# A fused attention and mixture-of-experts block: three score banks, and the output product of four pairs as one job

**Trace summary.** How to read it: one execution, slowest core, us unless ns; L and a number is a source line. 1 busy time by engine, 2 the same in 40 slices (tenths; PEclk the granted TensorE clock), 3 DMA queues, 4 the chain that set the end, 5 groups by cost and what they waited for, 6 DMA issues and landing times.

```text
span 501.7 us, 10753 instructions
## 1 busy us (share of the span) xinstructions
PE 432.2 (86%) x2809; PEld 312.1 (62%) x2809; DVE 371.9 (74%) x1417; ACT 358.1 (71%) x1096; POOL 321.3 (64%) x496
## 2 busy tenths in 40 slices
PE   3855373999998899998998999999999899989985
PEld 3745242766676666665776676666667566757663
DVE  5695242655651897898889789888978987997884
ACT  3351261656665987987997898799789789879864
POOL 3747578920001689688968958896796987787150
PEclk9999666999999999999999999999999999999999
DMA  8961012122221000001001000000100000010010
GB/s 232 321 215 47 26 42 68 54 71 79 74 66 42 1 3 22 1 13 32 3 1 28 17 1 24 21 3 2 35 9 2 22 24 2 1 42 2 2 43 12
DMA packets 29739, 21.37 MB, mean 43 GB/s; under 512 B 3528, under 2 KB 27376, under 8 KB 29552
## 3 DMA queue, kind: packets, MB, share of 16 engines
q1 hardware_dynamic: 26816, 16.46, 11.1%
q0 software_dynamic: 2048, 4.20, 2.9%
q10 hardware_dynamic: 816, 0.03, 0.1%
HBM read 12.41 MB, written 8.26 MB: 41 GB/s over the span
## 4 chain that ended last, share of the span: by engine, by line
PE 46%; DVE 17%; ACT 11%; POOL 10%; issue 9%; DMA 4%; another core or an unknown queue 1%; ACTq 1%; SPq 0%; DVEq 0%; POOLq 0%
PE bank L1107 6%; PE bank L960 5%; PE bank L962 5%; PE bank L1098 5%; PE bank L961 4%; PE bank L1175 4%; DVE arena_b L890 4%; POOL slot_x L415 3%; PE bank L1053 3%; DMA arena_b<-slot_x 3%; PE bank L1121 3%; PE bank L1088 3%; DVE arena_b L905 3%; DVE arena_b L867 3%; ACT arena_b L673 2%
## 5 line engine op out<-in xcount | busy, mean ns | idle before, releaser
L673 ACT ACTIVATE arena_b<-arena_b,nmx 128x130 f32<-128x130 f32 (+1 forms) x256 | 114.9, 458 | 28.7 <-DVE nmx L890 10.5
L890 DVE CUSTOM_DVE_ANT_0 arena_b<-bank,bias 128x130 f32<-128x130 f32 (+1 forms) x256 | 81.0, 354 | 29.7 <-PE bank L1107 15.6
L905 DVE TENSOR_SCALAR arena_b<-arena_b,rden 128x130 f32<-128x130 f32 (+1 forms) x256 | 86.4, 382 | 4.5
L428 POOL TENSOR_TENSOR rpow<-ssm,mhalf 128x8 f32<-128x8 f32 x32 | 53.0, 1656 | 35.0 <-DVE ssm L878 34.9
L1098 PE MATMUL bank<-ident,arena_b 128*128 128x128 f32 x384 | 67.0, 283 | 7.3 <-DVE arena_b L905 7.2
L441 POOL TENSOR_TENSOR arena_b<-arena_b,rnorm 128x512 f32<-128x512 f32 x64 | 67.1, 1049 | 5.0
L1098 PEld LDWEIGHTS bank<-ident,arena_b 128*128 128x128 f32 x384 | 43.8, 141 | 26.8 <-DVE arena_b L905 16.8
L1107 PE MATMUL bank<-arena_a 64*128 64x130 f32 (+1 forms) x512 | 59.5, 351 | 0.8 <-ACT arena_a L634 0.8
L425 POOL TENSOR_TENSOR rnorm<-ssm,mhalf 128x8 f32<-128x8 f32 x32 | 52.7, 1646 | 0.0
L673 ACT ACTIVATION_READ_ACCUMULATOR arena_b<-arena_b,nmx 128x1 f32 x256 | 50.9, 199 | 0.0
L611 ACT ACTIVATE arena_b<-bank 128x512 f32<-128x512 f32 x64 | 38.1, 595 | 16.8 <-PE bank L962 15.4
(11 more groups left out here) (205 smaller groups left out, 1042.8 us busy)
## 6 DMA issues: line engine op xcount, KB each, us to landing
slot_x<-probT SPq DMA_DIRECT2D x3, 832.0 KB, 8.8
arena_b<-slot_x SPq DMA_DIRECT2D x39, 64.0 KB, 2.0
slot_y<-arena_b SPq DMA_DIRECT2D x39, 64.0 KB, 1.5
arena_a<-in_L_attn_x_dram SPq DMA_DIRECT2D x2, 512.0 KB, 5.4
arena_b<-in_L_ffn_wd_dram SPq DMA_DIRECT2D x1, 1024.0 KB, 9.9
arena_b<-in_L_attn_Wkv_dram SPq DMA_DIRECT2D x1, 1024.0 KB, 9.1
arena_b<-in_L_attn_x_dram SPq DMA_DIRECT2D x8, 128.0 KB, 2.3
out_dram<-arena_b SPq DMA_DIRECT2D x8, 128.0 KB, 1.9
```

Source lines behind the costliest of these rows:

```text
L428: gp.tensor_tensor(rpow[:, j, :], ssm[:, j, :], mhalf[:, 0:HEADS // 2], ALU.pow).then_inc(g.pw, 1)
L673: sc.activation(prob[:, h % 4, c], sim[h % 2][:, c], ACT.Exp, scale=-1.0, bias=nmx[:, h % HEADS, t:t + 1], accum_out=den[:, h % HEADS, t:t ...
L890: ve.tensor_tensor_reduce(out=sim[h % 2][:, c], in0=bank[h % 2][:, c], in1=bias[:, c], scale=-SLOPES[h], scalar=3e38, op0=ALU.add, op1=ALU ...
L905: ve.tensor_scalar(pr, pr, rden[:, h % HEADS, t:t + 1], None, ALU.mult).then_inc(g.pn, 1)
```

**Old kernel.**

| | us |
|---|---|
| median of 3 runs (lowest, highest) | 499.76 (498.69, 502.02) |
| the profiled execution, and its span | 503.41, 501.7 |
| TensorE (PE) busy in the span | 432.2 (86%) |
| VectorE (DVE) busy | 371.9 (74%) |
| ScalarE (ACT) busy | 358.1 (71%) |
| GpSimd (POOL) busy | 321.3 (64%) |
| first expert tile on TensorE | at 83.01 |

**Computes.**

```python
xn = layernorm(x)
h  = layernorm(xn) * norm_g + norm_b
q, k, v = split_heads(h @ Wq), split_heads(xn @ Wkv)    # k, v: two null rows in front
sim  = (l2norm(q) * q_scale) @ (l2norm(k) * k_scale).T * 8 - slope[h] * distance
attn = softmax(causal(sim)) @ v
shared = (silu(xn @ sg_w.T) * (xn @ su_w.T)) @ sd_w.T
routed = sum over the two best experts e of w[e] * ((silu(xn @ wg[e].T) * (xn @ wu[e].T)) @ wd[e].T)
out  = x + heads_joined(attn) @ Wout + shared + routed
```

**Patch.** The scores get a third PSUM bank, `bank[6]`, and are issued by `pair_scores` in the odd step ahead, behind the pair's product with v. The turned probabilities of even heads alternate between two tiles. The output product of four pairs is one side job ("wo"), twice per item, with tokens as rows; the shared expert's down product and the null keys' share join it in the same bank, in float32 where it was split in two. The turning of the result ("yt") goes, and so does GpSimd's split of the shared expert's activations. In the start-up the splits of the first item's tokens go from GpSimd to ScalarE and VectorE, and the splits of the projection weights, the tokens for q and the null vectors change their places in the lists.

```diff
-DRAIN = 9
+DRAIN = 8
+RO = 6
-        sd = [sb("sd_hi", [P, 2, DIM], F32R), sb("sd_lo", [P, 2, DIM], F32R)]
+        sd = sb("sd", [P, 2, DIM])
-        probT = [sb(f"probT{i}", [P, 3 * P]) for i in range(2)]
+        probT = [sb(f"probT{i}", [P, 3 * P]) for i in range(3)]
+        def turned(p, half):
+            return probT[1] if half else probT[2 * (p % 2)]
-        oT = [sb(f"oT{i}", [P, SEQ]) for i in range(2)]
+        oT = [sb(f"oT{i}", [P, SEQ]) for i in range(RO)]
+        scores = [bank[0], bank[1], bank[6]]
 JOBS:
-  (7, "prev", "yt", 0, 0, 0)
+  (6, "prev", "wo", 1, 0, 0), (14, "own", "wo", 0, 0, 0)
 GpSimd, attention:
-                    if s in (7, 10) and "own" in whose:
...
-                        gp.tensor_copy(hss[0][:, c * SEQ:(c + 1) * SEQ], hs[:, c, :]).then_inc(g.sh_hi, 1)
-                        pool.wait_ge(g.sh_hi, 2 * b + c + 1)
-                        gp.tensor_tensor(hss[1][:, c * SEQ:(c + 1) * SEQ], hs[:, c, :],
-                                         hss[0][:, c * SEQ:(c + 1) * SEQ].bitcast(F32), ALU.subtract).then_inc(g.sh_lo, 1)
 GpSimd, start-up:
-                if n == 15:
-                    pool.wait_ge(g.t_ev, 12)
-                if n in (15, 22):
-                    entry("ahead", -1, [n // 22])
                 scatter(n)
 ScalarE, start-up:
             for i in range(4, 8):
                 turned_out(i)
+            sc.activation(xs1[0], xn1T[:, 0:SEQ], ACT.Copy).then_inc(g.xhi, 1)
...
             for i in range(8, 12):
                 turned_out(i)
+                if i == 8:
+                    act.wait_ge(g.t_ev, 9)
+                    sc.activation(xs2[0], xn2T[:, 0:SEQ], ACT.Copy).then_inc(g.xhi, 1)
+            for n in range(EARLY, len(groups)):
+                split_group(n)
 ScalarE, attention: oT behind the side jobs, probT[1] behind the exponentials
-                    if s == 6 and "prev" in whose:
...
-                        sc.activation(yT, bank[6][:, 0:SEQ], ACT.Copy).then_inc(g.yev, 1)
 VectorE, start-up:
+            dve.wait_ge(g.xhi, 1)
+            ve.tensor_tensor(xs1[1], xn1T[:, 0:SEQ], xs1[0].bitcast(F32), ALU.subtract).then_inc(g.xlo, 1)
             for n in range(EARLY):
                 split_group(n)
...
+            dve.wait_ge(g.xhi, 2)
+            ve.tensor_tensor(xs2[1], xn2T[:, 0:SEQ], xs2[0].bitcast(F32), ALU.subtract).then_inc(g.xlo, 1)
+            dve.wait_ge(g.wraw_hi, 2)
+            ve.tensor_tensor(wq[1][:], ...)      # moved up
+            ve.tensor_tensor(wkv[1][:], ...)     # moved up
             for n in range(EARLY, len(groups)):
                 split_group(n)
 VectorE, attention:
-                if kind == "yt":
+                if kind == "wo":
+                    rows = side[i][:, 0:SEQ].rearrange("p (t d) -> p t d", d=DIM)
...
+                    if c == 0:
+                        dve.wait_ge(g.res_in, 16 * (b + 1))
+                        ve.tensor_tensor(z0, rows, xres, ALU.add).then_inc(left[i], 1)
+                    else:
...
+                        ve.tensor_tensor(z1, rows, z0, ALU.add).then_inc(g.zc, 1)
...
-                    if s % 2 == 1:
-                        row_maxima(part, b, s)
+                    row_maxima(part, b, s)
...
-                    if s % 2 == 0:
-                        row_maxima(part, b, s)
 TensorE, side jobs:
+                if kind == "wo":
+                    whole = PAIRS * (b - c)
+                    pe.wait_ge(g.oev, whole + 4 * c + 4)
+                    if c:
+                        pe.wait_ge(g.pn_lo, b)
+                    else:
+                        pe.wait_ge(g.sh_h, 2 * b + 2)
                     for k in range(TB):
-                        ins = te.transpose(side[i][:, k * P:(k + 1) * P], yT[:, k * P:(k + 1) * P], ident[:])
+                        tk = slice(k * P, (k + 1) * P)
+                        rows = side[i][:, k * DIM:(k + 1) * DIM]
+                        for p in range(4 * c, 4 * c + 4):
+                            ins = te.matmul(rows, oT[(whole + p) % RO][:, tk], wo[:, p, :], start=p == 4 * c, stop=False)
+                        if k == TB - 1:
+                            ins.then_inc(g.oread, 1)
+                        if c:
+                            ins = te.matmul(rows, pnT[:, tk], unull[:], start=False, stop=True)
+                        else:
+                            for q in range(2):
+                                ins = te.matmul(rows, hs[:, q, tk], sd[:, q, :], start=False, stop=q == 1)
+            def pair_scores(b, h):
+                first = HEADS * b + h
+                if first >= 2:
+                    pe.wait_ge(g.ttr, TB * (first - 1))
+                for q0, c0, c1 in ((0, 0, K0), (P, K0, KS)):
+                    for half in range(2):
+                        r = slice(half * DH, (half + 1) * DH)
+                        ins = te.matmul(scores[(first + half) % 3][:, c0:c1], qT[r, h // 2, q0:q0 + P],
+                                        kT[r, h // 2, 0:c1 - c0], start=True, stop=True)
+                ins.then_inc(g.sps, 2)
 TensorE, one step: before it was product with v, transposes, scores of pair s (even s), side jobs,
 output product of one pair; now it is
+                    (transposes of head s - 3)
+                    for job in todo:
+                        side_job(job, b)
+                    (product with v of the pair, odd s - 4)
+                    if s % 2 and s + 1 < HEADS and "own" in whose:
+                        pair_scores(b, s + 1)
+                    if s == HEADS - 1 and "own" in whose and "next" in whose:
+                        for i, of in enumerate(last_turned(part, b)):
+                            if of:
+                                pe.wait_ge(left[i], of)
+                        pair_scores(b + 1, 0)
-                        te.matmul(bank[6][:, 0:SEQ], wo[:, p % PAIRS, :], oT[p % 2][:], start=p == 0,
-                                  stop=p == -1).then_inc(g.oread, 1)
```

More of the change, by code:

```diff
@@ L200, in build @@
             "xhi", "xlo", "late_hi", "late_lo", "ksq", "red", "ssm_ready", "pw", "r_ready", "kqn",
-            "sh_th", "sh_a", "sh_h", "sh_hi", "sh_lo", "shd",
+            "sh_th", "sh_a", "sh_h",
             "sps", "ttr", "exp", "rd", "pn", "ptps", "ptev_a", "ptev_d", "pvd", "oev", "oread",
-            "pnc", "pn_hi", "pn_lo", "yev", "zc", "fin", "stored", "res_in", "gath", "passed", "now",
+            "pnc", "pn_hi", "pn_lo", "zc", "fin", "stored", "res_in", "gath", "passed", "now",
         ]}
@@ L301, in build @@
                    ([raw_sd[:, c * P:(c + 1) * P] for c in range(2)],
-                    [t[:].rearrange("p c d -> p (c d)") for t in sd], "d")]
+                    [sd[:].rearrange("p c d -> p (c d)")], "d")]
         EARLY = 4
@@ L579, in _ @@
             sc.activation(wkv[0][:], raw_w[:, INNER:3 * INNER], ACT.Copy).then_inc(g.wraw_hi, 1)
-            for n in range(EARLY, len(groups)):
-                split_group(n)
             act.wait_ge(g.small_in, 16 * 8)
@@ L646, in entry @@
                 for s in steps:
+                    for job in behind(part, b, s, 1):
+                        side_out(*job)
                     h = head_at(part, s, 5)
                     if h is not None and h % 2:
[L649 to L661, removed]
-                    if s == 6 and "prev" in whose:
-                        act.wait_ge(g.oread, PAIRS * b)
-                        act.wait_ge(g.fin, b)
-                        sc.activation(yT, bank[6][:, 0:SEQ], ACT.Copy).then_inc(g.yev, 1)
+                        n = PAIRS * b + h // 2
+                        act.wait_ge(g.pvd, n + 1)
+                        if n >= RO:
+                            act.wait_ge(g.oread, (n - RO) // 4 + 1)
+                        sc.activation(oT[n % RO][:], opair, ACT.Copy).then_inc(g.oev, 1)
                     h = head_at(part, s, 1)
@@ L675, in entry @@
                                           accum_out=den[:, h % HEADS, t:t + 1]).then_inc(g.exp, 1)
+                    h = head_at(part, s, 3)
+                    if h is not None and h % 2 == 1:
+                        act.wait_ge(g.ptps, HEADS * b + h + 1)
+                        if part != "first" or h >= 2:
+                            act.wait_ge(g.pvd, PAIRS * b + h // 2)
+                        sc.activation(turned(h // 2, 1)[:], bank[3][:, 0:3 * P], ACT.Copy).then_inc(g.ptev_a, 1)
             entry("ahead", -1, range(AHEAD))
+            nulls()
             def experts():
@@ L804, in _ @@
             ve.tensor_copy(tile_expert[:], tef2[:]).then_inc(g.slots_ready, 1)
+            dve.wait_ge(g.xhi, 1)
+            ve.tensor_tensor(xs1[1], xn1T[:, 0:SEQ], xs1[0].bitcast(F32), ALU.subtract).then_inc(g.xlo, 1)
             for n in range(EARLY):
                 split_group(n)
+            dve.wait_ge(g.rstd_ready, 3)
+            dve.wait_ge(g.xn1b_ready, 1)
+            dve.wait_ge(g.nm2_ready, 1)
+            for t in range(NT):
```

(137 more changed lines are left out.)

48 lines of the change are left out of this document (21 added, 27 removed), and 6 rows, old and new, of the table JOBS.

**After the run.** New time over old: 1.0384, so slower.

The change makes the kernel slower: 520.35 us median (516.50 to 526.33) against 500.56 us (498.69 to 502.73), ratio 1.0384, 95% interval 1.0342 to 1.0425. Ratios compare fast runs alone, with runs of the kernel before taken beside them, and one of the ten runs of the changed kernel, 526.33 us, was a slow one, so they differ a little from the quotients of the medians. The profiled execution took 518.26 us, with a span of 516.5 us.

A forecast was written before the change was run, and what follows sets the result against it. The prediction took the token scatter on GpSimd to gate the start-up and TensorE to pace the loop (busy 47.70 of 50 us). Start-up, TensorE's work, waits and tail: 500 - 7 + 3 - 5 - 1 = 490 us, range 480 to 501.

The forecast's parts named there:

- The loop: Attention loop, paced by TensorE: 3 us more for its work over eight items, 5 us less for waits.
- the term of -5 us for waits: Attention loop: a third of the some 15 us that TensorE's waits could give back over 330 us of loop.
- The wait that was to shrink: TensorE's idle before the probabilities' transposes, behind VectorE's normalization: 4.2 us of 160, to be relaxed by the earlier scores.
- TensorE's work: Loop: output product from 4.8 to 5.0 to 5.6 us per item, partly offset; charged 0.4 us, 3 us over eight items.
- The slow side: Loop: output product's two 3 us blocks starve VectorE and ScalarE, 2 us per item, about 509 us; slower by over 1%: 0.13.
- The start-up: Token scatter on GpSimd gates the expert stage: about 7 us off the end, if the projections ahead keep up.
- Both stops of the stream: Start-up: GpSimd's scatters stop twice for the first tokens' split, 6.0 us and 1.2 us; both were to go.
- The tail: End of the kernel: loses a ScalarE copy and a transpose, about 1 us.

**Why the prediction was wrong.**

The prediction was 490 us, 10 us faster; the kernel takes 520.35 us against 500.56, 1.0384 times as long. The main cause is the new order of the entries in the step lists of TensorE, ScalarE and VectorE. With the three lists put back and all else of the change kept (third score bank, output product of four pairs as a side job, new start-up), the kernel took 498.76 us, 21.6 us less. With TensorE's list alone put back it took 509.93 us. Taken in this sequence, about half of the loss is in TensorE's list and half in the other two together; the other two alone were not put back.

- **The loop, predicted 2 us faster in all, is 15.1 us slower over seven items and 4.1 us in the last one.** This is the step that failed: the term of -5 us for waits. It took the most that waits could give back from TensorE's idle (2.3 us in 50), let the earlier scores give back a third of that, and never asked what the new order could add. Seven items of the kernel before and of the changed one (length; busy PE, PEld, DVE, ACT, POOL; granted clock):

```profile
163.20:461.00 297.80, 281.04 (x1960) 197.77 (x1960) 255.31 (x1018) 253.75 (x790) 238.35 (x362) 1.00 0.05 13
```

```profile
158.80:471.70 312.90, 275.84 (x2060) 203.46 (x2059) 247.26 (x1021) 254.17 (x780) 224.82 (x334) 0.99 0.05 12
```

  TensorE's idle rose from 16.8 to 37.1 us, its work fell by 5.2. The wait that was to shrink did so, from 4.2 to 2.0 us in 160 us ahead of the transposes, but the waits ahead of projections, turning and output product rose from 3.1 to 15.9 us in 160 (6.4, 4.0 and 5.5). Nor did the earlier scores spare VectorE a wait. The change moved them ahead of three transposes only, while VectorE's own list now asks for its row maxima ahead of its side jobs in every step; its idle there, put down to the scores, rose from 15.6 to 53.7 us.
- **How the order makes the waits.** A side job fills a bank that ScalarE (or VectorE) must evacuate before the next side job of that bank. With the side jobs ahead of the product with v and the scores, an odd step's side job has only three transposes (0.30 us) between it and the end of the even step's. In one such place TensorE then stood from 322.13 to 324.04 us, 1.91 us, until ScalarE's copy was done; a part of this stop is a delay of some 1.2 us, once per item, that no trace explains. ScalarE's own list puts the evacuation first, so that a late side job holds up the exponentials behind it. The Trainium skill says in "PSUM — Partial Sum Buffer", section "Engine vs sequencer instructions", that the queues of ScalarE, VectorE and GpSimd are strict FIFO; the trace agrees: at that place the records have the projection over at 321.36, but ScalarE, idle until 322.15, evacuated it only from 322.90, behind the copy that stands ahead in its list. Other orders of TensorE's list, the rest as in the change, moved the time with what stands in that gap: the scores there (0.87 us), the product with v behind the side jobs, gave 507.61 us; the product with v there instead gave 512.85 us; both of them there, and only three transposes between the odd step's side jobs and the next even step's, gave 524.10 us. How the 21.6 us divide among the single waits stays open.
- **TensorE's work, predicted to grow by 0.4 us per item, did not.** The output product's 32 records took 15.0 / 112 = 0.134 us each, 4.3 us per item, below the 4.8 us of before. The 0.157 to 0.174 us of the transposes were too dear a stand-in: they come in bursts of three or four, and a short burst counts the whole length of its last record (three took 0.49 us, eight of the output product 1.05). With the lists put back TensorE is busy 279.1 us over seven items, 281.0 before, and an item takes 42.44 us, before 42.54. So what the change keeps apart from the order neither costs nor gains anything clear per item; the block of the output product was not run by itself.
- **The slow side was named for the wrong reason.** The prediction's way to 509 us was the block of the output product starving the other engines. The block is there (one with the shared expert's share runs from 329.70 to 332.38 us, 2.68 us of TensorE in one piece), and the wait of the other one, 5.5 us in 160 for the shared expert's evacuation, is real, but moving that one to the other bank gave 522.90 us, no gain, and with the same blocks in the old order the kernel is as fast as before.
- **The start-up, predicted 7 us faster, gave 4.4 at the start of the loop.** In the six other traces with the same start-up (the changed kernel with only its orders or one bank altered) the loop starts 3.0 to 6.6 us earlier (at 156.6 to 160.2). GpSimd's timeline after the change, in the columns of the earlier trace rows, two scatters of before, and the end of the start-up after it:

```profile
39.25 4.05 POOL L419 DMA_INDIRECT slot_x<-arena_a,slot  x1 [0.30 <-issue]
...
54.28 0.96 POOL L419 DMA_INDIRECT slot_x<-arena_a,slot  x1 [0.30 <-issue]
55.55 0.96 POOL L419 DMA_INDIRECT slot_x<-arena_a,slot  x1 [0.31 <-issue]
...
73.22 0.96 POOL L419 DMA_INDIRECT slot_x<-arena_a,slot  x1 [0.31 <-issue]
```

```profile
59.84 1.45 POOL L415 DMA_INDIRECT slot_x<-arena_a,slot  x1 [0.30 <-issue]
61.59 1.89 POOL L415 DMA_INDIRECT slot_x<-arena_a,slot  x1 [0.30 <-issue]
```

```profile
75.47 3.65 SPq L346 DMA_DIRECT2D arena_b<-slot_x  x8
...
78.27 0.56 ACT L591 ACTIVATE unull<-bank 32x128 fp32r<-32x128 f32 x2 [7.48 <-remote]
...
78.86 0.28 DVE L829 TENSOR_TENSOR unull<-bank,unull 32x128 fp32r<-32x128 f32 x1 [7.63 <-ACT unull L591]
...
80.19 0.68 PE L1167 MATMUL bank<-ident,arena_b 128*128 128x128 f32 x2 [14.73 <-issue]
```

  Both stops of the stream are gone, as predicted, but one earlier scatter took 4.05 us instead of 0.96, so the last one starts at 73.22 instead of 78.98. This is no chance: all seven traces with this start-up have it, 4.05 to 4.06 us at 38.97 to 39.25. In each it runs beside VectorE's two subtractions for the low halves of the projection weights (here 39.06 to 42.47), which the change moved up; before, these ran from 59.22 to 62.65, beside the only two scatters longer than 1.23 us. That the subtractions are the reason was not tried. The tokens of the experts are then fetched from 75.47 on, before from 81.24, but the experts wait for something else: the null vectors' product, moved behind the projections, which ScalarE copies only at 78.27 and which TensorE's list now awaits ahead of the first expert tile. That tile is at 80.19, before at 83.01. Why ScalarE stood 7.48 us ahead of that copy is open.
- **The tail, predicted 1 us shorter, is not.** From the last item's token split to the end it is 44.8 us in the changed kernel, 42.2 with the lists put back (453.7 to 495.9), 40.7 before.

All that the change brings apart from the order is thus 1.7 us by the medians (498.76 against the 500.44 us of the kernel before run beside it; ratio 0.9964, 0.9942 to 0.9986).

**What to carry to other kernels.**

A bound from the idle time of the busiest engine says what a new order can give back, never what it can add: for each entry that moves in an in-order list, count what now stands between a bank's filling and its next use, on the engine that fills it and on the one that empties it. Where a change mixes a new order with new work, putting the old order back alone tells the two apart in one run. A wait that shrinks or moves (VectorE's for scores, 34.7 to 2.5 us in 250 with the side jobs last in TensorE's list, in a kernel that got 3.75 us slower) is no sign of a gain; only the time per item is.

**What the runs showed of the hardware.**

A stop of TensorE can cost a second time, by its clock. In the changed kernel TensorE stood from 322.13 to 324.04 us. Stretches of 1 us behind it (length, busy PE, PEld, DVE, ACT, POOL, granted clock, DMA share, GB/s):

```profile
325.00:326.00 1.00, 1.00 (x7) 0.51 (x6) 0.96 (x4) 1.00 (x4) 0.92 (x2) 0.57 0.07 16
326.00:327.00 1.00, 1.00 (x8) 0.49 (x4) 0.65 (x2) 0.99 (x2) 1.00 (x2) 0.50 0.00 0
327.00:328.00 1.00, 1.00 (x8) 0.94 (x8) 0.00 (x0) 0.86 (x4) 0.92 (x2) 0.50 0.00 0
328.00:329.00 1.00, 1.00 (x8) 0.39 (x5) 0.09 (x1) 0.40 (x2) 1.00 (x2) 0.72 0.00 0
```

About a microsecond after it had begun again the granted clock fell to 0.50, the 1.2 GHz level, until after 328 us. The scores then took 1.59 us, from their start to the next operation's, instead of 0.87.

The length of the stop alone does not decide it. In the same kernel a stop of 2.61 us (274.98 to 277.59) was followed by such a fall, and one of 1.95 us (413.68 to 415.63) by none; with the output product on the other bank a stop of 2.63 us (459.30 to 461.93) left the clock at 1.00, and with the scores ahead of the side jobs the clock fell to 0.50 right behind a stop of 1.08 us (177.99 to 179.07). The clock is also not what made the changed kernel slower: over its seven items it was 0.99 of full speed in the mean, and these two falls are the only ones in its loop. By the granted clocks they take some 3.4 us of work at full speed, an estimate.

TensorE's busy share does not rank these kernels. With the side jobs last in TensorE's list it is busy 293.32 of 320.90 us (91%) over seven items, in the changed kernel, which does the same work, 275.84 of 312.90 (88%); but the first takes 45.84 us per item and the second 44.70. The Trainium skill says in "Perfetto Trace Analysis", section "Identifying the Most-Contended Engine", that matmul busy time is not a good measure of how close a kernel is to roofline, because pipelined instructions look smaller in the trace. The traces agree that overlap changes the busy time: the matmuls of 256 columns in the product with v, 220 records of 404 and 405 ns on average, count as 36.9 us over seven items before and as 46.1 with TensorE's list alone put back, where the records overlap less. So part of the waits hides in the busy time.
